# Low parts of the attention probabilities: one engine per pair of key tiles in place of a split of each pair's columns

**Profile.** How to read it: one execution, slowest core, us unless ns; L and a number is a source line. 1 busy time by engine, 2 the same in 40 slices (tenths; PEclk the granted TensorE clock), 3 DMA queues, 4 the chain that set the end, 5 groups by cost and what they waited for, 6 DMA issues and landing times. The chain is left out here.

```text
span 979.0 us, 15161 instructions
## 1 busy us (share of the span) xinstructions
PE 888.0 (91%) x4766; PEld 610.4 (62%) x4766; DVE 795.8 (81%) x1874; ACT 542.7 (55%) x754; POOL 580.1 (59%) x496
## 2 busy tenths in 40 slices
PE   5849999899999999989999999998996999999994
PEld 4425666566666656656666665665664777777773
DVE  7937898989988899898898989989885776666664
ACT  2521555555554555555555455555554677777773
POOL 3621777677775767767677676766754444433433
PEclk9975999999999999999999999999998999999998
DMA  4667030330303313032030321303000000000001
GB/s 135 201 204 268 16 82 3 95 73 11 93 4 82 69 29 82 1 97 67 16 82 15 82 65 32 82 2 103 22 1 38 6 33 22 32 32 32 32 32 44
DMA packets 25756, 59.13 MB, mean 60 GB/s; under 512 B 4704, under 2 KB 13920, under 8 KB 22368
## 3 DMA queue, kind: packets, MB, share of 16 engines
q1 hardware_dynamic: 25696, 58.35, 21.9%
HBM read 37.32 MB, written 14.20 MB: 53 GB/s over the span
## 5 line engine op out<-in xcount | busy, mean ns | idle before, releaser
L722 POOL TENSOR_TENSOR rest<-prob 128x832 f16<-128x832 f32 (+3 forms) x320 | 440.6, 1383 | 218.7 <-ACT prob L804 217.2
L846 DVE TENSOR_REDUCE mpart<-s_max 128x1 f32<-128x512 f32 (+3 forms) x640 | 377.4, 603 | 75.4 <-PE s_max L954 42.7
L804 ACT ACTIVATE prob<-s_t 128x1024 f32<-128x1024 f32 (+1 forms) x320 | 286.8, 896 | 262.0 <-PE s_t L969 151.0
L954 PE MATMUL s_max<-ks,qs 96*128 96x512 f32 (+3 forms) x640 | 288.8, 456 | 38.5 <-DVE mpart L846 33.1
L1010 PE MATMUL acc<-prob,vs 128*99 128x512 bf16 (+3 forms) x640 | 226.5, 359 | 4.1 <-issue 1.9
L1012 PE MATMUL acc<-rest,vs 128*99 128x512 f16 (+3 forms) x640 | 215.9, 348 | 0.0
L969 PE MATMUL s_t<-qs,ks 128*128 128x512 f32 (+3 forms) x640 | 206.2, 395 | 0.4 <-ACT prob L804 0.4
L954 PEld LDWEIGHTS s_max<-ks,qs 96*128 96x128 f32 x640 | 125.4, 197 | 86.5 <-DVE mpart L846 51.7
L722 DVE TENSOR_TENSOR rest<-prob 128x192 f16<-128x192 f32 (+2 forms) x320 | 171.0, 536 | 2.4 <-ACT prob L804 2.4
L969 PEld LDWEIGHTS s_t<-qs,ks 128*128 128x128 f32 x640 | 123.0, 198 | 9.6 <-issue 0.6
L1270 PE MATMUL f_ring<-f_hi,ffn_w_hi 128*128 128x512 f32 x256 | 105.0, 410 | 4.4 <-DVE f_full L1229 3.1
(11 more groups left out here) (136 smaller groups left out, 1041.3 us busy)
## 6 DMA issues: line engine op xcount, KB each, us to landing
ks<-k_parts SPq DMA_DIRECT2D x48, 256.0 KB, 6.4
qs<-q_parts SPq DMA_DIRECT2D x46, 256.0 KB, 4.1
vs<-v_parts SPq DMA_DIRECT2D x16, 396.0 KB, 4.8
ql<-y_lat SPq DMA_DIRECT2D x12, 512.0 KB, 2.9
q_parts<-qh SPq DMA_DIRECT2D x16, 256.0 KB, 2.2
q_parts<-ql SPq DMA_DIRECT2D x2, 2048.0 KB, 14.8
ffn_w_raw<-in_ffn_w SPq DMA_DIRECT2D x8, 352.0 KB, 3.1
out<-f_res SPq DMA_DIRECT2D x8, 256.0 KB, 2.3
```

What stands on the lines that cost most here:

```text
L722: eng.tensor_tensor(rest[n][:, columns], prob[n][:, columns], prob[n][:, :].bitcast(BF16)[:, 1::2][:, columns], ALU.subtract).then_inc(don ...
L804: act.activation(prob[k % NP_BUF][:, 0:width], s_t[k % 2][:, 0:width], ACT.Exp, scale=ESCALE).then_inc(exp_done, 1)
L846: dve.reduce_max(mpart[job % 2][:, t, c:c + 1], s_max[n % 2][:, 0:width], AX.X)\
L954: last = pe.matmul(bank[:, 0:width], qs[e][0:SROWS, q:q + P], ks[e][0:SROWS, c * GT:c * GT + width], start=True, stop=not diagonal)
```

**Starting point.**

- median of three runs: 978.89 us
- profiled execution, its own time: 980.97 us
- its span in the trace: 979.0 us
- TensorE (PE) busy: 888.0 us, 91%
- VectorE (DVE) busy: 795.8 us, 81%
- GpSimd (POOL) busy: 580.1 us, 59%
- ScalarE (ACT) busy: 542.7 us, 55%
- mean granted TensorE clock: 0.964 of full speed

**Reference program.**

```python
# x: (2, 2048, 128); 8 query heads, 2 KV heads, head size 128, latent size 32
scores = jnp.einsum('bqhrd,bkhd->bhrqk', q, k) * scale
scores = jnp.where(causal, scores, jnp.finfo(scores.dtype).min)
probs = jax.nn.softmax(scores, axis=-1)
y = jnp.einsum('bhrqk,bkhd->bqhrd', probs, v)
y = y.reshape(Bq, Tq, N_HEADS * HEAD_DIM)
return y @ wo
# around it:
x = x + _layernorm(attention(_layernorm(x)))
x = x + _layernorm(feed_forward(_layernorm(x)))
```

**Change tried.** The split of columns is gone. Each pair's `rest` is computed whole by one engine: by GpSimd for every pair of the first seven heads and of the last head up to pair 29, and from pair 30 to 39 of the last head by VectorE for even pairs and by GpSimd for odd ones. TensorE waits only for the engine that has the pair.

```diff
-POOL_SHARE = 0.84
-POOL_SHARE_END = 0.4
...
-def rest_columns(k, last=False):
-    width = PAIRS[k % STEPS].width
-    cut = int(width * (POOL_SHARE_END if last and k > (NCH - LEAD) // 2 + LAG else POOL_SHARE)) // 64 * 64
-    return slice(0, cut), slice(cut, width)
+def on_vector(number):
+    h, k = divmod(number, STEPS)
+    if h == HEADS - 1 and k > (NCH - LEAD) // 2 + LAG:
+        return k % 2 == 0
+    return False
+
+VECTOR_RESTS = list(itertools.accumulate(on_vector(number) for number in range(HEADS * STEPS)))
+
+def rests_before(number):
+    vector = VECTOR_RESTS[number] - on_vector(number)
+    return vector if on_vector(number) else number - vector
...
-        def take_rest(eng, k, number, columns, done):
-            n = k % NP_BUF
+        def take_rest(eng, number, done):
+            n, width = number % STEPS % NP_BUF, PAIRS[number % STEPS].width
             eng.wait_ge(exp_done, FREE_ST + number + 1)
-            eng.tensor_tensor(rest[n][:, columns], prob[n][:, columns],
-                              prob[n][:, :].bitcast(BF16)[:, 1::2][:, columns], ALU.subtract).then_inc(done, 1)
+            eng.tensor_tensor(rest[n][:, 0:width], prob[n][:, 0:width],
+                              prob[n][:, :].bitcast(BF16)[:, 1::2][:, 0:width], ALU.subtract).then_inc(done, 1)
...  # GpSimd, in each step p of a head (k = p + LAG)
-                        if k is not None:
-                            take_rest(pool, k, h * STEPS + k, rest_columns(k, last)[0], rest_pool)
+                        if k is not None and not on_vector(h * STEPS + k):
+                            take_rest(pool, h * STEPS + k, rest_pool)
...  # VectorE, in each step p (k = p + LAG - 1)
-                            if k is not None:
-                                take_rest(dve, k, h * STEPS + k, rest_columns(k, last)[1], rest_dve)
+                            if k is not None and on_vector(h * STEPS + k):
+                                take_rest(dve, h * STEPS + k, rest_dve)
...  # TensorE, before it multiplies pair p
-                    pe.wait_ge(rest_dve, h * STEPS + p + 1)
-                    pe.wait_ge(rest_pool, h * STEPS + p + 1)
+                    number = h * STEPS + p
+                    pe.wait_ge(rest_dve if on_vector(number) else rest_pool, rests_before(number) + 1)
```

More of the change, by code:

```diff
@@ L19 @@
+import itertools
 import numpy as np
@@ L759, in _ @@
                 for k in range(LAG):
-                    take_rest(pool, k, k, rest_columns(k)[0], rest_pool)
+                    if not on_vector(k):
+                        take_rest(pool, k, rest_pool)
                 def body(h, last):
@@ L935, in _ @@
                 for k in range(LAG - 1):
-                    take_rest(dve, k, k, rest_columns(k)[1], rest_dve)
+                    if on_vector(k):
+                        take_rest(dve, k, rest_dve)
                 heads(body)(dve)
```

**Predicted.** The prediction took TensorE to pace attention, waiting for VectorE's score maxima. Of 30 us of waiting, 10 stay with the division and 3 are new waits for GpSimd: 17 us gained, 962 us, range 950 to 977.

**Outcome.** The edit saved 3.2% of the run time.

The changed kernel takes 949.40 us (median of five runs, 947.88 to 953.30), the kernel before 979.32 us on the same chip. The ratio is 0.9683, with a 95% interval of 0.9664 to 0.9702: 30 us faster.

The account below looks back on a forecast made before the run.

Parts of the forecast that it names:

- the direction: Whole kernel: faster, with a chance of 0.74, against 0.15 for within 0.5% and 0.11 for slower.
- the path: Attention: TensorE sets the pace and idles for score maxima VectorE has yet to read, about 30 us; most should go.
- the size: Whole kernel: 17 us gained, giving 962 us, range 950 to 977.
- VectorE's load: Attention: without its piece, 0.57 us a step on average, VectorE falls from 89.2 to about 65 of 100 us.
- the price of a wait: Attention: the sum started from about 30 us of TensorE's waiting for maxima and counted 17 us of it as gained.
- what stays: VectorE's division of an ended job, ahead of a maximum and held up by GpSimd: a third or so, 10 us, remains.
- GpSimd's pace: Full pairs: GpSimd takes about 1.89 us for 1024 columns against TensorE's step of about 1.87, even or 0.1 us behind.
- new waits for GpSimd: Attention: TensorE's added waiting for GpSimd, put at 3 us and taken off the gain.
- the strongest way to be slower: All full pairs: slowed or late GpSimd becomes the pace, 192 at 0.15 us more, maxima's waits kept: about 990 us.
- the tail: Last head's tail: an alternation replaces a split of the same columns, worth near zero.

**Why the prediction had the direction and the path right and the size wrong.**

**The main cause.** The kernel became 30 us faster (ratio 0.9683) because VectorE no longer makes a subtraction in every step that is held up by GpSimd's running instruction and delays the score maxima, for whose two banks TensorE waits. Putting an unused subtraction of the same size back into VectorE's row took the changed kernel from 949.4 to 1046.8 us. Putting a maximum of the same unhindered duration (0.34 us) there took it to 952.8 us only. So it is the hold-up and not VectorE's load that was paid for.

The hold-up can be added up over a whole trace: the duration of each subtraction piece and of each of the 64 divisions of ended jobs, less the shortest of its form (0.341 us for 192 columns, 0.207 for 64, 0.273 for a division). The pieces of the last head's tail are left out.

| kernel | VectorE's pieces: number, mean | mean division | hold-up in all | time |
|---|---|---|---|---|
| changed, division behind the second maximum | none | 0.77 us | 32 us | 939.5 us |
| changed | none | 1.04 us | 49 us | 949.4 us |
| changed, spare maximum | none that is held up | 0.96 us | 44 us | 952.8 us |
| before | 248 of 192 columns, 0.56 us; 62 of 64, 0.40 us | 0.62 us | 89 us | 979.3 us |
| before, 64 columns for VectorE | 310 of 64 columns, 0.57 us | 0.95 us | 155 us | 1030.2 us |
| changed, spare subtraction | 248 of 192 columns, 0.82 us; 62 of 64, 0.39 us | 1.00 us | 178 us | 1046.8 us |

Against the changed kernel, the three with pieces have 40, 106 and 129 us more of hold-up and are 30, 81 and 97 us slower: about 0.75 us of time for each us of hold-up, in all three.

**Right: the path.** The prediction read that TensorE paces attention, and that its idle time is the wait for VectorE's maxima. That wait fell from 33.1 to 15.8 us as recorded, and TensorE's busy share rose from 95.5 to 97.9 of 100 us.

**Wrong: the price of a wait.** The forecast was 962 us, in a range from 950 to 977; the median is 949.4. The sum took the recorded waits, about 30 us (33.1 over the whole span), as all that could be won, and let 17 us of it go. The recorded waits indeed fell by 17.3 us, but the profiled time fell by 27.5. Two things were left out of the price:

- A wait costs more than the idle time shown. In one head of 81.30 us the recorded waits for maxima were 4.2 us, and 1.9 in the 77.93 us after: 2.3 us less, for 3.37 us of time. A wait recorded as 1.01 us was an interval of 1.226 us between two matmul starts that is 0.027 without it, so 1.20 us; one recorded as 0.66 us cost 0.96. A matmul is drawn longer than the distance to the next start, as the two lines of the kernel before below show (0.39 us drawn, 0.23 apart), and that length hides the first part of a gap.
- The clock. Before, the granted clock fell to half (1.2 GHz) for some 3 us in the third, the fifth and the seventh head. Ahead of one of them TensorE was busy only 4.46 of 6 us, from 306 to 312 us. A head with a dip took 82.7 us in place of 81.3, so they cost 4.2 us. After the change there is none until the last head's tail. The prediction didn't speak of the clock. What sets a dip off stays open: the heads between had the same 4.4 to 4.6 us of idle time and no dip.

```profile
319.28 0.39 PE L1010 MATMUL acc<-prob,vs 128*99 128x512 bf16 x1
319.51 0.38 PE L1012 MATMUL acc<-rest,vs 128*99 128x512 f16 x1
```

Stretches of TensorE, weight loads, VectorE, ScalarE and GpSimd before the change, with the clock after them:

```profile
306.00:312.00 6.00, 4.46 (x21) 2.56 (x21) 6.00 (x11) 3.07 (x3) 3.43 (x3) 1.00 0.01 3
312.50:315.50 3.00, 3.00 (x11) 1.94 (x11) 1.98 (x6) 1.62 (x2) 1.17 (x2) 0.50 0.00 0
```

The first has gaps. The second runs at half the clock and shows no gap at all: TensorE counts as fully busy and starts 11 matmuls in 3 us, where 100 us of attention at the full clock have 562, or 17 in 3 us.

Over the eight heads the two add up. They took 28.7 us less; 18.3 of that is idle time of TensorE, 4.2 are the dips, and the 6.2 left over are, by estimate, the parts of gaps that drawn matmuls had hidden. So TensorE's "busy" time in attention fell by 10.4 us with the same matmuls. Over the whole span it fell by 8.7, from 888.0 to 879.3, as the stage ahead of attention ran longer at half the clock in that one execution.

On the first point the Trainium skill, in "Perfetto Trace Analysis", section "Per-engine timelines", says that TensorE's end time is estimated from the size of the instruction and not observed. The trace agrees: the first line's end lies 0.16 us behind the second's start, on one engine.

**Partly right: what stays.** The prediction let about a third, 10 us, of the waiting stay with the division of an ended job, which stands ahead of a maximum and is held up by GpSimd. The hold-up grew as it said: the 64 divisions went from 0.62 to 1.04 us on average. But of the recorded waits 15.8 us stayed, about half, and moving the division behind the second maximum took away 6.5 of them, not 10; 9.3 us were left. In time that move was worth 10 us (939.5 after 949.4). That this is the same figure as the forecast's is luck, as one is time and the other recorded waiting.

**Wrong: VectorE's load.** It was to fall from 89 to about 65 of 100 us; measured are 77.6. From 150 to 250 us the pieces taken out had 25.5 us of drawn time. But all of VectorE's drawn durations add up to 101 us there, in 89.2 us of busy time, so each overlaps its neighbour and taking one out frees less than its length; and the ten divisions grew from 5.8 to 10.2 us. As the spare maximum shows, load alone was nearly free, so this miss hardly moved the time.

**Right: GpSimd's pace.** The prediction worked out 1.89, 1.68 and 0.82 us for 1024, 896 and 384 columns; measured are 1.91, 1.68 and 0.84. It allowed 3 us of new waits for GpSimd. There was none: TensorE waited once for GpSimd's `rest`, 1.3 us before and 1.2 after. In steady heads GpSimd is busy 87 of 100 us and still waits for ScalarE, so the strongest way to be slower, GpSimd as the pace of the full pairs, did not come about. Its price of 990 us doesn't follow from its own terms either: 192 pairs at 0.15 us are 29 us, which with all waits kept gives 1008 us.

**Right: the tail.** The alternation in the last head's tail was put at near zero. Alone on the kernel before it took 980.3 us, a ratio of 1.0006 (0.9991 to 1.0021).

**Open.** Cutting VectorE's share from 192 to 64 columns cost 5%, at the same price for each us of hold-up as in the other kernels (the table). Why it brought so much hold-up was only seen, not varied: GpSimd's instruction is 0.2 us longer then (1.80 us for 960 columns against 1.61 for 832), and 192 of VectorE's 310 pieces began while one ran and were held up, in place of 133.

**What to carry to other kernels.**

Splitting an elementwise operation with two inputs in SBUF between VectorE and GpSimd can cost more than it takes off GpSimd: look whether VectorE's instructions end just behind GpSimd's, and compare the mean with the shortest of the same form. If one is held up ahead of work that TensorE waits for, take it out of the row, or move it behind that work; here that was 30 us and a further 10 us. Price a wait of TensorE by the distance of matmul starts, and look at the granted clock of the stretch behind it: here the idle time shown was 18.3 of the 28.7 us won in attention.

**What the runs showed of the hardware that was not expected.**

- The unhindered duration of a VectorE instruction says little on what it costs: 0.34 us of subtraction in each full step added 97 us over 310 steps (0.31 us a step), 0.34 us of maximum 3.4 us (0.01 us a step).
- A held-up VectorE instruction ends at a fixed distance behind the GpSimd instruction that it met: 0.21 to 0.22 us for the subtraction of 192 columns, 0.08 to 0.09 for that of 64, 0.14 to 0.15 for the division, in every one of the 173 cases of the kernel before.
- The piece shrunk to 64 columns lasted as long on average as that of 192: 0.572 us both.
- With more waits the clock dips multiply. In the kernel with the spare subtraction, the granted clock over 150 to 250 us was 0.96, and over 350 to 450 us 0.98; in the changed kernel it was 1.00 in both. From 105 to 710 us the clock was at half for 51 us in the kernel with the spare subtraction, for 41 us in that with 64 columns for VectorE, for 10 us in the kernel before and not at all in the changed one. By the price above (some 1.4 us for a dip of 3.4) the 51 us are an estimated 21 of the 97 us.

```profile
150.00:250.00 100.00, 87.38 (x476) 56.58 (x475) 92.16 (x167) 47.89 (x62) 74.84 (x44) 0.96 0.19 44
350.00:450.00 100.00, 90.65 (x509) 59.17 (x506) 93.07 (x172) 51.93 (x66) 79.33 (x47) 0.98 0.19 44
```

This is that kernel, in the same columns as before: TensorE is down to 87.4 and 90.7 of 100 us, GpSimd to 74.8 and 79.3, though its instructions got longer. The whole chain had slowed. VectorE was busy 92 to 93 of 100 us, but 0.48 us of each full piece in that was hold-up, on average.
